# A mixture-of-experts convolution block: 256 columns of one copy move from ScalarE to GpSimd, and the router's bias moves from a GpSimd sum into a matmul

## The chip, the cores and the metric

The kernel runs on one core of a Trainium2 chip. A core has five engines that run beside each other, each taking its own instructions in order: TensorE (PE in the profile, its weight loads PEld), VectorE (DVE), ScalarE (ACT), GpSimd (POOL), and SyncE (SP), which here only issues transfers. They wait for each other by semaphores. The metric is the device time of one execution in microseconds (us). The kernel before takes 2488.29 us, the median of three runs (2487.68 to 2491.3).

## The reference

The input x has 32 images of 256 channels and 80 x 80 pixels, so 204,800 pixels ("tokens"). Everything is float32:

```
x_in   = silu(bn1(w1 @ x))                         # 256 -> 128 channels, 1x1
logits = tokens @ router_w.T + router_b            # 4 experts
probs  = softmax(logits); top 2 kept, renormalised -> wd[N, 4]
ye     = silu(ebn(tokens @ ew[e, :, :, 1, 1].T))   # 4 experts, 128 -> 128
out_moe= sum over e of ye[e] * wd[e]
out    = silu(bn3(w3 @ out_moe)) + x               # 128 -> 256, residual
```

## The kernel before

**Tiling.** The tokens are cut into 400 chunks of 512 columns. A chunk is held with channels on the 128 partitions; x has two blocks of 128 channels, so a chunk of x is 128 x 1024. Every product is made at nearly full precision by splitting each operand into a high part (rounded to the matmul's type, fp32r) and a low part (the rest): `product` (line 728) issues high x high, high x low and low x high.

**A chunk's way.** ScalarE rounds x to `x_hi` (`high_x`, line 444). GpSimd makes `x_lo` = x - x_hi (`split_x`, line 409). TensorE makes `ps_tok` from both (`conv`), ScalarE applies silu and makes `tok_hi`, VectorE makes `tok_lo` (line 646). TensorE then makes the four experts' `ps_y` (`expert`), ScalarE their silu (line 481), VectorE multiplies each by its gate (line 657) and adds them (line 671), ScalarE and VectorE split the sum (`mix_hi`, `mix_lo`), TensorE makes the output (`output`, two halves through the one buffer `ps_out`), ScalarE its silu (line 508), GpSimd adds x to it (`residual`, line 417), and ScalarE issues the store. 

**The router** works on pairs of chunks, so its steps run once in two chunks. TensorE makes the logits in two parts side by side (`router`, lines 757 and 759); VectorE turns them (`turn_logits`, line 596); GpSimd adds the two parts (`part_sums`, 347), adds the bias `rb` (`whole_logits`, 356) and makes all differences of two experts' logits (`differences`, 365). VectorE compares and counts (605, 613, 622), ScalarE makes signs (`flips`), GpSimd makes `sign` (376) and `signed` (385), VectorE sums `signed` to the gap of the two best (`gaps`, 631), ScalarE takes its tanh, GpSimd makes the weights (392, 402), and VectorE turns them (639). SyncE writes them to memory and reads them back spread over all partitions as `gates`.

**Order.** It is written out by hand. `run_steps` runs a step function for s from -10 on each engine; each engine's step names which chunk each operation works on at that step, the same in both kernels except where the diff shows it. The one of GpSimd is in lines 420 to 429, that of VectorE in lines 683 to 700, where `gaps(s + 4)` stands between `low_tokens(s + 7)` and `add(s - 1, 2)`. A pair therefore has two steps of GpSimd: one with the sum of the parts, the logits and the differences, and one with `sign`, `signed`, `turn_sign` and `weights`; both have one `x_lo` and one `residual`.

Of the kernel before, what the change touches and what calls it, by code (L numbers as in the profile page):

```python
# [5 lines left out]
P = 128  # L6
F32 = mybir.dt.float32
F32R = mybir.dt.float32r
BF16 = mybir.dt.bfloat16
ACT = mybir.ActivationFunctionType  # L10
ALU = mybir.AluOpType
# [4 lines left out]
CHUNK = 512  # L16

BLOCK = 32


QUARTERS = 4
HALF = CHUNK // 2
BLOCKS = HALF // BLOCK

X_CHUNKS = 16
OUT_CHUNKS = 5
TOK_SLOTS = 9
# [14 lines left out]

EARLY_CHUNKS = 4

TINY = 1.1754943508222875e-38


def moe_conv_kernel(
# [24 lines left out]
    E = router_w.shape[0]  # L73
# [16 lines left out]
    with ctx:  # L90
        def sb(name, shape, dt=F32):
            return ctx.enter_context(nc.sbuf_tensor(name, shape, dt))

        def sem(name):
            return ctx.enter_context(nc.semaphore(name))


        x_ring = sb("x_ring", [P, KC, X_CHUNKS * CHUNK])
        out_ring = sb("out_ring", [P, CO, OUT_CHUNKS * CHUNK])
        x_hi = sb("x_hi", [P, 2, KC, CHUNK], F32R)  # L100
        x_lo = sb("x_lo", [P, 2, KC, CHUNK], F32R)
        tok_hi = sb("tok_hi", [P, TOK_SLOTS, CHUNK], F32R)
# [26 lines left out]

        rb = sb("rb", [P, E])  # L130
        tie = sb("tie", [P, E, E])
        turned_logits = sb("turned_logits", [P, BLOCKS, BLOCK])
        G8 = [P, BLOCKS, E]
        part_sum = sb("part_sum", G8)
        diff = sb("diff", [P, BLOCKS, E, E])
# [44 lines left out]
        out_stored = [sem(f"out_stored{n}") for n in range(OUT_CHUNKS)]  # L180
        x_hi_made = sem("x_hi_made")
        x_lo_made = sem("x_lo_made")
        conv_done = sem("conv_done")
# [4 lines left out]
        logits_turned = sem("logits_turned")  # L188
        part_summed = sem("part_summed")
        logits_made = sem("logits_made")  # L190
# [39 lines left out]
        def exists(n):  # L230
            return 0 <= n < n_chunks

        def pair(n):
            return n // 2

        def starts_pair(n):
            return exists(n) and n % 2 == 0
# [10 lines left out]
        def moved(n, slots):  # L248

            return 16 * sum(len(parts_of(m)) for m in range(n % slots, n + 1, slots))  # L250

        def x_place(o):

            at = o % X_CHUNKS * CHUNK
            return slice(at, at + CHUNK)
# [12 lines left out]
        def _(sp):  # L268
# [7 lines left out]
            with nc.allow_non_contiguous_dma(reason="batch norm parameters, once"):  # L276
                for dst, bn1, ebn, bn3 in ((bn_v, bn1_v, ebn_v, bn3_v), (bn_g, bn1_g, ebn_g, bn3_g),
# [3 lines left out]
                    sp.dma_start(dst[:, 1 + E:NBN], bn3.rearrange("(j p) -> p j", p=P)).then_inc(params_in, 16)  # L281
            sp.dma_start(rb[:, :], router_b.rearrange("(a e) -> a e", a=1).to_broadcast([P, E])).then_inc(params_in, 16)
            sp.dma_start(w1_raw[:, :], w1).then_inc(params_in, 16)
# [46 lines left out]
        def _(pool):  # L330
# [4 lines left out]
            nc.gpsimd.memset(router_hi[:, :].bitcast(F32), 0.0).then_inc(consts_made, 1)  # L335
            pool.wait_ge(consts_made, 4)
            nc.gpsimd.affine_select(out=ident[:, :], in_=ident[:, :], compare_op=ALU.not_equal, fill=1.0, base=0,
# [4 lines left out]

            def part_sums(n):

                if starts_pair(n):
                    pool.wait_ge(logits_turned, pair(n) + 1)
                    nc.gpsimd.tensor_tensor(part_sum[:, :, :], turned_logits[:, :, 0:E],
                                            turned_logits[:, :, E:2 * E], ALU.add).then_inc(part_summed, 1)

            def whole_logits(n):  # L350

                if starts_pair(n):
                    pool.wait_ge(part_summed, pair(n) + 1)
                    if n >= 2:
                        pool.wait_ge(signed_made, pair(n))
                    nc.gpsimd.tensor_tensor(logits[:, :, :], part_sum[:, :, :],
                                            rb[:, :].unsqueeze(1).broadcast_to(G8), ALU.add).then_inc(logits_made, 1)

# [37 lines left out]
            def weights(n):  # L396

                if starts_pair(n):
                    pool.wait_ge(sign_turned, pair(n) + 1)
                    if n >= 2:  # L400
                        pool.wait_ge(gates_turned, pair(n))
                    nc.gpsimd.tensor_tensor(weight[:, :, :], turned_sign[:, :, :], half_in[:, :, :], ALU.add)\
                        .then_inc(weight_made, 1)

            def split_x(n):

                if exists(n):
                    pool.wait_ge(x_hi_made, n + 1)
                    nc.gpsimd.tensor_tensor(x_lo[:, n % 2], x_ring[:, :, x_place(n)], x_hi[:, n % 2].bitcast(F32),  # L409
                                            ALU.subtract).then_inc(x_lo_made, 1)  # L410
# [8 lines left out]

            def step(s):  # L420
                split_x(s + 9)
                part_sums(s + 6)
                whole_logits(s + 6)
                half_signs(s + 5)
                signed_logits(s + 5)
                differences(s + 6)
                residual(s - 3)
                turn_sign(s + 5)
                weights(s + 5)
# [4 lines left out]
        def _(act):  # L434
# [3 lines left out]
            def high_x(n):  # L438

                if exists(n):  # L440
                    act.wait_ge(x_loaded[n % X_CHUNKS], moved(n, X_CHUNKS))
                    if n >= 2:
                        act.wait_ge(conv_done, n - 1)
                    nc.scalar.activation(x_hi[:, n % 2], x_ring[:, :, x_place(n)], ACT.Copy).then_inc(x_hi_made, 1)  # L444

# [83 lines left out]
        def _(dve):  # L529
# [36 lines left out]
            for k in range(KC):  # L566
                split_weights(k, k)

            t = ROUTER_TURN
            turned = ps_y[:, t % 2, 0:E].unsqueeze(1).broadcast_to([P, QUARTERS, E])  # L570
            dve.wait_ge(consts_made, 6)
            dve.wait_ge(w_turned, t + 1)
# [17 lines left out]
            def turn_logits(n):  # L590

                if starts_pair(n):
                    dve.wait_ge(router_done, n + 2)
                    if n >= 2:
                        dve.wait_ge(part_summed, pair(n))
                    nc.vector.transpose(turned_logits[:, :, :].rearrange("p b c -> p (b c)"), ps_logits[:, 0:HALF])\  # L596
                        .then_inc(logits_turned, 1)
# [107 lines left out]
        def _(pe):  # L705
# [6 lines left out]

            pe.wait_ge(consts_made, 6)
            for k in range(KC):
# [31 lines left out]
            def router(n):  # L746


                if exists(n):
                    pe.wait_ge(tok_lo_made, n + 1)  # L750
                    if n % 2 == 0 and n >= 2:
                        pe.wait_ge(logits_turned, pair(n))
                    for part in range(2):
                        q = n % 2 * 2 + part
                        tokens = slice(part * HALF, (part + 1) * HALF)
                        weights = slice(q * P, (q + 1) * P)
                        nc.tensor.matmul(ps_logits[:, 0:HALF], router_both[:, weights],  # L757
                                         tok_hi[:, n % TOK_SLOTS, tokens], start=(q == 0), stop=False)
                        last = nc.tensor.matmul(ps_logits[:, 0:HALF], router_hi[:, weights],  # L759
                                                tok_lo[:, n % TOK_SLOTS, tokens], start=False,  # L760
                                                stop=(q == QUARTERS - 1))
                    last.then_inc(router_done, 1)
# [62 lines left out]
```

## Time and profile before

| | |
|---|---|
| median of 3 runs | 2488.29 us (2487.68 to 2491.3) |
| the profiled execution | 2490.71 us, of which the span of the profile is 2489.0 us |
| TensorE, VectorE, ScalarE, GpSimd busy in the span | 98%, 98%, 98%, 91% |
| x_lo (line 409) and residual (line 417), GpSimd | 400 of each, 2407 and 2408 ns |
| x_hi (line 444), ScalarE | 400, 1280 ns |
| granted clock of TensorE, mean | 0.999 |

How it is read: the instructions of one engine overlap in the records, since each is shown from its start of work to the acknowledgement of its last write, while the next one has begun. What an instruction costs its engine is therefore the distance from its start to the start of the next one; where the next one waits, that distance is longer. An engine that waits for less than the tail of its last instruction still counts as busy.

### The profile page before, as it was taken

How to read it: one execution, taken by the hardware profiler on the slowest of the kernel's cores; microseconds unless marked ns; L12 is line 12 of the kernel's file. 1: busy time of each engine (PE TensorE's matmuls, PEld its weight loads, DVE VectorE, ACT ScalarE, POOL GpSimd, SP SyncE). 2: the span in 40 equal slices, each digit the busy share in tenths (PEclk: the TensorE clock that was granted, in tenths of full speed). 3: DMA queues.
4: the chain of work that ended last, by engine and by line, in shares of the span. 5: the costliest groups of instructions: out<-in, count | busy, mean ns of one | idle time of the engine just before them, and what ended most of it. 6: DMA issues, size and time to landing. Idle time of an engine off the chain costs nothing.

```text
span 2489.0 us, 44108 instructions
## 1 busy us (share of the span) xinstructions
PE 2443.4 (98%) x11209; PEld 1965.2 (79%) x11209; DVE 2435.0 (98%) x4837; ACT 2435.5 (98%) x4403; POOL 2256.1 (91%) x2210
## 2 busy tenths in 40 slices
PE   4999999999999999999999999999999999999997
PEld 3788888888888888888888788888888888888885
DVE  4999999999999999999999999999999999999998
ACT  4999999999999999999999999999999999999997
POOL 4899999999999999999999999999999999999995
PEclk9999999999999999999999999999999999999999
DMA  6799999999999999999999999999999999999996
GB/s 231 285 345 350 351 349 349 346 343 348 349 353 350 347 350 346 344 349 350 350 347 353 345 344 350 344 351 354 346 346 352 344 349 346 346 356 345 347 334 238
DMA packets 317827, 847.69 MB, mean 341 GB/s; under 512 B 52484, under 2 KB 69256, under 8 KB 266376
## 3 DMA queue, kind: packets, MB, share of 16 engines
q1 hardware_dynamic: 204424, 635.13, 72.7%
q10 hardware_dynamic: 113152, 209.74, 22.3%
q8 instruction: 93, 1.52, 0.2%
q14 instruction: 158, 1.29, 0.1%
HBM read 631.79 MB, written 212.99 MB: 339 GB/s over the span
## 4 chain that ended last, share of the span: by engine, by line
PE 89%; DVE 6%; issue 3%; ACT 1%; SPq 0%; DMA 0%; POOLq 0%; ACTq 0%; DVEq 0%
PE ps_y L734 40%; PE ps_out L734 22%; PE ps_tok L734 20%; PE ps_logits L759 3%; PE ps_logits L757 3%; DVE ps_y L657 2%; DVE acc L671 2%; DVE tok_lo L646 1%; DVE acc L657 1%; ACT ps_y L481 0%; DVE mix_lo L677 0%; DVE turned_logits L596 0%; ACT tok_hi L459 0%; ACT out_ring L508 0%; ACT ps_tok L450 0%
## 5 line engine op out<-in xcount | busy, mean ns | idle before, releaser
L481 ACT ACTIVATE ps_y<-ps_y,shift 128x512 f32<-128x512 f32 x1600 | 1320.4, 901 | 4.5 <-PE ps_y L734 4.1
L409 POOL TENSOR_TENSOR x_lo<-x_ring,x_hi 128x1024 fp32r<-128x1024 f32 x400 | 962.6, 2407 | 21.4 <-ACT x_hi L444 21.4
L417 POOL TENSOR_TENSOR out_ring<-out_ring,x_ring 128x1024 f32<-128x1024 f32 x400 | 963.2, 2408 | 16.3 <-ACT out_ring L508 16.3
L657 DVE TENSOR_TENSOR ps_y<-ps_y,gates 128x512 f32<-128x512 f32 x1200 | 830.7, 692 | 2.1 <-ACT ps_y L481 2.0
L508 ACT ACTIVATE out_ring<-ps_out,shift 128x512 f32<-128x512 f32 x800 | 747.5, 934 | 4.2 <-PE ps_out L734 2.6
L734 PE MATMUL ps_y<-tok_hi,wT_hi 128*128 128x512 f32 x1600 | 627.6, 392 | 2.8 <-DVE mix_lo L677 2.5
L734 PE MATMUL ps_y<-tok_hi,wT_lo 128*128 128x512 f32 x1600 | 624.7, 390 | 0.0
L734 PE MATMUL ps_y<-tok_lo,wT_hi 128*128 128x512 f32 x1600 | 623.1, 389 | 0.0
L671 DVE TENSOR_TENSOR acc<-ps_y,acc 128x512 f32<-128x512 f32 x800 | 542.4, 678 | 0.7 <-issue 0.5
L444 ACT ACTIVATE x_hi<-x_ring 128x1024 fp32r<-128x1024 f32 x400 | 511.8, 1280 | 0.6 <-DMA x_ring<-in_x_dram 0.6
L450 ACT ACTIVATE ps_tok<-ps_tok,shift 128x512 f32<-128x512 f32 x400 | 364.2, 910 | 21.9 <-PE ps_tok L734 21.9
L734 PEld LDWEIGHTS ps_y<-tok_lo,wT_hi 128*128 128x128 f32 x1600 | 300.4, 188 | 65.6
L734 PEld LDWEIGHTS ps_y<-tok_hi,wT_hi 128*128 128x128 f32 x1600 | 300.9, 188 | 57.7 <-DVE mix_lo L677 6.5
L459 ACT ACTIVATE tok_hi<-ps_tok 128x512 fp32r<-128x512 f32 x400 | 346.0, 865 | 0.2
L734 PE MATMUL ps_out<-mix_hi,wT_hi 128*128 128x512 f32 x800 | 335.2, 419 | 5.1 <-ACT out_ring L508 3.4
L734 PEld LDWEIGHTS ps_y<-tok_hi,wT_lo 128*128 128x128 f32 x1600 | 301.2, 188 | 46.8
L491 ACT ACTIVATE mix_hi<-ps_y 128x512 fp32r<-128x512 f32 x400 | 333.0, 833 | 3.6 <-DVE ps_y L671 3.6
L734 PE MATMUL ps_tok<-x_hi,wT_hi 128*128 128x512 f32 x800 | 314.1, 393 | 11.2 <-DVE tok_lo L646 10.6
L734 PE MATMUL ps_out<-mix_lo,wT_hi 128*128 128x512 f32 x800 | 313.7, 392 | 0.0
L734 PE MATMUL ps_tok<-x_lo,wT_hi 128*128 128x512 f32 x800 | 313.2, 391 | 0.0
L734 PE MATMUL ps_tok<-x_hi,wT_lo 128*128 128x512 f32 x800 | 313.1, 391 | 0.0
L734 PE MATMUL ps_out<-mix_hi,wT_lo 128*128 128x512 f32 x800 | 313.0, 391 | 0.0
(63 smaller groups left out, 3605.5 us busy)
## 6 DMA issues: line engine op xcount, KB each, us to landing
gates<-gates_dram SPq DMA_DIRECT2D x400, 1024.0 KB, 7.0
x_ring<-in_x_dram SPq DMA_DIRECT2D x384, 512.0 KB, 8.4
out_dram<-out_ring ACTq DMA_DIRECT2D x384, 512.0 KB, 7.7
x_ring<-in_x_dram SPq DMA_DIRECT2D x32, 256.0 KB, 7.5
out_dram<-out_ring ACTq DMA_DIRECT2D x32, 256.0 KB, 6.9
gates_dram<-weight_T SPq DMA_DIRECT2D x200, 16.0 KB, 2.7
out_ring<-in_L_conv_ew_dram SPq DMA_DIRECT2D x1, 2304.0 KB, 10.8
w_raw<-in_L_conv_w_dram SPq DMA_DIRECT2D x2, 128.0 KB, 11.2
```

Source lines behind the costliest of these rows:

```text
L409: nc.gpsimd.tensor_tensor(x_lo[:, n % 2], x_ring[:, :, x_place(n)], x_hi[:, n % 2].bitcast(F32), ALU.subtract).then_inc(x_lo_made, 1)
L417: nc.gpsimd.tensor_tensor(out_ring[:, :, out_place(n)], out_ring[:, :, out_place(n)], x_ring[:, :, x_place(n)], ALU.add).then_inc(res_adde ...
L444: nc.scalar.activation(x_hi[:, n % 2], x_ring[:, :, x_place(n)], ACT.Copy).then_inc(x_hi_made, 1)
L450: nc.scalar.activation(ps_tok[:, :], ps_tok[:, :], ACT.Silu, bias=shift[:, 0:1]).then_inc(tok_silu, 1)
L459: nc.scalar.activation(tok_hi[:, n % TOK_SLOTS], ps_tok[:, :], ACT.Copy).then_inc(tok_hi_made, 1)
L481: nc.scalar.activation(ps_y[:, e], ps_y[:, e], ACT.Silu, bias=shift[:, 1 + e:2 + e])\
L491: nc.scalar.activation(mix_hi[:, n % 2], ps_y[:, E - 1], ACT.Copy).then_inc(mix_hi_made, 1)
L508: nc.scalar.activation(out_ring[:, j, out_place(n)], ps_out[:, :], ACT.Silu, bias=shift[:, 1 + E + j:2 + E + j]).then_inc(out_silu[j], 1)
L657: nc.vector.tensor_tensor(where.rearrange("p (b c) -> p b c", c=BLOCK), ps_y[:, e].rearrange("p (b c) -> p b c", c=BLOCK), gates[:, n % GA ...
L671: nc.vector.tensor_tensor(where, ps_y[:, e], acc[:, e - 1], ALU.add).then_inc(sum_made[e], 1)
L734: last = nc.tensor.matmul(where, w, v, start=(t == 0), stop=(t == len(terms) - 1))
L757: nc.tensor.matmul(ps_logits[:, 0:HALF], router_both[:, weights], tok_hi[:, n % TOK_SLOTS, tokens], start=(q == 0), stop=False)
```

## The change

ScalarE copies only the first 384 columns of each of the two channel blocks of `x_hi` (768 in all), and GpSimd a new instruction `high_x_rest` copies the last 128 of each (256 in all) directly ahead of `split_x`, which waits for both. The parts of the logits and the bias are no longer added in two GpSimd instructions but in one: the bias is put into `ps_logits` by a matmul that stands first in each pair's group. Its weights `bias_rows` hold the high part of the bias in row 0 and the low part in row 32, zeros between, and its moving operand is all ones; 33 rows are used. VectorE has three small instructions at the start that split the bias, GpSimd two more memsets.

```diff
+X_HIGH_REST = 128
...
-            def part_sums(n):
+            def whole_logits(n):
 
                 if starts_pair(n):
                     pool.wait_ge(logits_turned, pair(n) + 1)
-                    nc.gpsimd.tensor_tensor(part_sum[:, :, :], turned_logits[:, :, 0:E],
-                                            turned_logits[:, :, E:2 * E], ALU.add).then_inc(part_summed, 1)
-
-            def whole_logits(n):
-
-                if starts_pair(n):
-                    pool.wait_ge(part_summed, pair(n) + 1)
                     if n >= 2:
                         pool.wait_ge(signed_made, pair(n))
-                    nc.gpsimd.tensor_tensor(logits[:, :, :], part_sum[:, :, :],
-                                            rb[:, :].unsqueeze(1).broadcast_to(G8), ALU.add).then_inc(logits_made, 1)
+                    nc.gpsimd.tensor_tensor(logits[:, :, :], turned_logits[:, :, 0:E],
+                                            turned_logits[:, :, E:2 * E], ALU.add).then_inc(logits_made, 1)
...
+            def high_x_rest(n):
+
+                if exists(n):
+                    pool.wait_ge(x_loaded[n % X_CHUNKS], moved(n, X_CHUNKS))
+                    if n >= 2:
+                        pool.wait_ge(conv_done, n - 1)
+                    at = x_place(n).stop
+                    nc.gpsimd.tensor_copy(x_hi[:, n % 2, :, CHUNK - X_HIGH_REST:CHUNK],
+                                          x_ring[:, :, at - X_HIGH_REST:at]).then_inc(x_rest_made, 1)
+
             def split_x(n):
 
                 if exists(n):
+                    pool.wait_ge(x_rest_made, n + 1)
                     pool.wait_ge(x_hi_made, n + 1)
...
             def step(s):
+                high_x_rest(s + 9)
                 split_x(s + 9)
-                part_sums(s + 6)
                 whole_logits(s + 6)
...
-                    nc.scalar.activation(x_hi[:, n % 2], x_ring[:, :, x_place(n)], ACT.Copy).then_inc(x_hi_made, 1)
+                    at = x_place(n).start
+                    most = CHUNK - X_HIGH_REST
+                    nc.scalar.activation(x_hi[:, n % 2, :, 0:most], x_ring[:, :, at:at + most], ACT.Copy)\
+                        .then_inc(x_hi_made, 1)
...
+            nc.vector.tensor_copy(bias_hi[0:BLOCK + 1, :], bias_in[0:BLOCK + 1, :]).then_inc(bias_split, 1)
+            dve.wait_ge(bias_split, 1)
+            dve.wait_ge(consts_made, 8)
+            high = bias_rows[0:1, :].rearrange("p (q c) -> p q c", q=QUARTERS)[:, :, 0:E]
+            low = bias_rows[BLOCK:BLOCK + 1, :].rearrange("p (q c) -> p q c", q=QUARTERS)[:, :, 0:E]
+            nc.vector.tensor_copy(high, bias_in[0:1, :].unsqueeze(1).broadcast_to([1, QUARTERS, E])).then_inc(bias_split, 1)
+            nc.vector.tensor_tensor(low, bias_in[BLOCK:BLOCK + 1, :].unsqueeze(1).broadcast_to([1, QUARTERS, E]),
+                                    bias_hi[BLOCK:BLOCK + 1, :].bitcast(F32).unsqueeze(1).broadcast_to([1, QUARTERS, E]),
+                                    ALU.subtract).then_inc(bias_split, 1)
...
-                        dve.wait_ge(part_summed, pair(n))
+                        dve.wait_ge(logits_made, pair(n))
                     nc.vector.transpose(turned_logits[:, :, :].rearrange("p b c -> p (b c)"), ps_logits[:, 0:HALF])\
...
+                    if n % 2 == 0:
+                        if n == 0:
+                            pe.wait_ge(bias_split, 3)
+                        nc.tensor.matmul(ps_logits[:, 0:HALF], bias_rows[0:BLOCK + 1, :], ones[0:BLOCK + 1, :],
+                                         start=True, stop=False)
...
-                                         tok_hi[:, n % TOK_SLOTS, tokens], start=(q == 0), stop=False)
+                                         tok_hi[:, n % TOK_SLOTS, tokens], start=False, stop=False)
```

On GpSimd, in the steady part of the program, the instructions of one pair of chunks stood like this before (the names are those of the kernel; the number behind a name pair is partitions x elements):

```order
L347 TENSOR_TENSOR part_sum<-turned_logits 128x32
L356 TENSOR_TENSOR logits<-part_sum,rb 128x32
L365 TENSOR_TENSOR diff<-logits 128x128
L417 TENSOR_TENSOR out_ring<-out_ring,x_ring 128x2x512
L409 TENSOR_TENSOR x_lo<-x_ring,x_hi 128x1024
L376 TENSOR_TENSOR sign<-flip,half_in 128x32
L385 TENSOR_TENSOR signed<-sign,logits 128x32
L417 TENSOR_TENSOR out_ring<-out_ring,x_ring 128x2x512
L392 TENSOR_TENSOR turned_sign<-sign,tanh_gap 128x32
L402 TENSOR_TENSOR weight<-turned_sign,half_in 128x32
L409 TENSOR_TENSOR x_lo<-x_ring,x_hi 128x1024
```

And this is the same pair of chunks on GpSimd in the changed kernel; CAST is the new copy:

```order
L356 TENSOR_TENSOR logits<-turned_logits 128x32
L365 TENSOR_TENSOR diff<-logits 128x128
L428 TENSOR_TENSOR out_ring<-out_ring,x_ring 128x2x512
L412 CAST x_hi<-x_ring 128x2x128
L420 TENSOR_TENSOR x_lo<-x_ring,x_hi 128x1024
L376 TENSOR_TENSOR sign<-flip,half_in 128x32
L385 TENSOR_TENSOR signed<-sign,logits 128x32
L428 TENSOR_TENSOR out_ring<-out_ring,x_ring 128x2x512
L392 TENSOR_TENSOR turned_sign<-sign,tanh_gap 128x32
L402 TENSOR_TENSOR weight<-turned_sign,half_in 128x32
L412 CAST x_hi<-x_ring 128x2x128
L420 TENSOR_TENSOR x_lo<-x_ring,x_hi 128x1024
```

Ten GpSimd instructions of a pair stay as they were, `part_sum` is gone, and two copies came in, one of them between the turned logits and `signed`, the other behind `weight`.

On TensorE, the router of a pair's first chunk stands behind the last output matmul of the step; in the changed kernel it reads:

```order
L758 MATMUL ps_out<-mix_lo,wT_hi 128x512
L780 MATMUL ps_logits<-ones,bias_rows 128x256
L786 MATMUL ps_logits<-tok_hi,router_both 128x256
L788 MATMUL ps_logits<-tok_lo,router_hi 128x256
L786 MATMUL ps_logits<-tok_hi,router_both 128x256
L788 MATMUL ps_logits<-tok_lo,router_hi 128x256
L758 MATMUL ps_y<-tok_hi,wT_hi 128x512
```

The row of `bias_rows` is new; nothing else on TensorE changed its place.

## Rows read from the trace of the kernel before

**Rows 1.** Busy time by stretch: microseconds busy (instructions), granted clock, DMA share, GB/s.
```profile
600.00:1200.00 600.00, 599.97 (x2771) 484.74 (x2770) 598.25 (x1189) 600.00 (x1089) 557.55 (x546) 1.00 0.97 349
```

**Rows 2.** Timeline of GpSimd over one pair: start us, duration us, instruction [idle before].
```profile
1202.31 0.25 POOL L347 TENSOR_TENSOR part_sum<-turned_logits 128x32 f32<-128x32 f32 x1 [0.50 <-DVE turned_logits L596]
1202.64 0.24 POOL L356 TENSOR_TENSOR logits<-part_sum,rb 128x32 f32<-128x32 f32 x1
1202.95 0.40 POOL L365 TENSOR_TENSOR diff<-logits 128x128 f32<-128x128 f32 x1
1203.32 2.41 POOL L417 TENSOR_TENSOR out_ring<-out_ring,x_ring 128x1024 f32<-128x1024 f32 x1
1205.68 2.41 POOL L409 TENSOR_TENSOR x_lo<-x_ring,x_hi 128x1024 fp32r<-128x1024 f32 x1
1208.04 0.26 POOL L376 TENSOR_TENSOR sign<-flip,half_in 128x32 f32<-128x32 f32 x1
1208.38 0.25 POOL L385 TENSOR_TENSOR signed<-sign,logits 128x32 f32<-128x32 f32 x1
```

**Rows 3.** Timeline of VectorE, same pair, around the turned logits and the gap.
```profile
1201.79 0.44 DVE L596 STREAM_TRANSPOSE turned_logits<-ps_logits 128x256 f32<-128x256 f32 x1
1202.15 0.65 DVE L646 TENSOR_TENSOR tok_lo<-ps_tok,tok_hi 128x512 fp32r<-128x512 f32 x1
1202.73 0.67 DVE L671 TENSOR_TENSOR acc<-ps_y,acc 128x512 f32<-128x512 f32 x1
...
1207.43 0.69 DVE L657 TENSOR_TENSOR ps_y<-ps_y,gates 128x512 f32<-128x512 f32 x1
1208.03 0.68 DVE L646 TENSOR_TENSOR tok_lo<-ps_tok,tok_hi 128x512 fp32r<-128x512 f32 x1
1208.67 0.19 DVE L631 TENSOR_REDUCE gap<-signed 128x8 f32<-128x32 f32 x1
1208.77 0.68 DVE L671 TENSOR_TENSOR acc<-ps_y,acc 128x512 f32<-128x512 f32 x1
1209.40 0.70 DVE L657 TENSOR_TENSOR ps_y<-ps_y,gates 128x512 f32<-128x512 f32 x1
...
1213.92 0.44 DVE L596 STREAM_TRANSPOSE turned_logits<-ps_logits 128x256 f32<-128x256 f32 x1
```

**Rows 4.** Waits of all engines, totals: engine tile line, releaser, us, times, longest.
```profile
POOL part_sum L347 <- DVE turned_logits L596: 118.0, 198, 4.5
PEld ps_out L734 <- issue: 115.6, 398, 1.3
```

**Rows 5.** Instructions of line 347: durations ns min/median/max, first and last start us.
```profile
L347 POOL TENSOR_TENSOR part_sum<-turned_logits x200: 248/253/257, 37.1 to 2440.3; 128x32 f32<-128x32 f32 x100
```

**Rows 6.** Groups of instructions by form on GpSimd: busy us, mean ns of one.
```profile
L409 POOL TENSOR_TENSOR x_lo<-x_ring,x_hi 128x1024 fp32r<-128x1024 f32 x400 | 962.6, 2407 | 21.4 <-ACT x_hi L444 21.4
L334 POOL MEMSET router_both<- 128x640 f32 x1 | 0.6, 631 | 0.0
L337 POOL TENSOR_SCALAR_AFFINE_SELECT ident<-ident 128x128 f32<-128x128 f32 x1 | 0.3, 293 | 0.2 <-POOL router_hi L335 0.2
L340 POOL TENSOR_SCALAR_AFFINE_SELECT tie<-tie 128x16 f32<-128x16 f32 x1 | 0.2, 216 | 0.0
L332 POOL MEMSET ident<- 128x128 f32 x1 | 0.2, 204 | 0.3 <-POOLq L814 0.3
```

**Rows 7.** Timeline of ScalarE around one copy of x.
```profile
1203.02 1.27 ACT L444 ACTIVATE x_hi<-x_ring 128x1024 fp32r<-128x1024 f32 x1
1203.97 0.86 ACT L481 ACTIVATE ps_y<-ps_y,shift 128x512 f32<-128x512 f32 x1
```

**Rows 8.** Timeline of TensorE, two router matmuls of 256 columns.
```profile
1206.35 0.28 PE L757 MATMUL ps_logits<-tok_hi,router_both 128*128 128x256 f32 x1
1206.46 0.28 PE L759 MATMUL ps_logits<-tok_lo,router_hi 128*128 128x256 f32 x1
```

**Rows 9.** Timeline of VectorE in the setup, one of its small instructions.
```profile
19.20 0.17 DVE L573 CAST router_both<-ps_y 128x16 fp32r<-128x16 f32 x1
```

More of the change, by code:

```diff
@@ L128, in moe_conv_kernel @@
         shift = sb("shift", [P, NBN])
-        rb = sb("rb", [P, E])
+        bias_in = sb("bias_in", [P, E])
+        bias_hi = sb("bias_hi", [P, E], F32R)
+        bias_rows = sb("bias_rows", [P, P], F32R)
+        ones = sb("ones", [P, HALF], F32R)
         tie = sb("tie", [P, E, E])
@@ L133, in moe_conv_kernel @@
         G8 = [P, BLOCKS, E]
-        part_sum = sb("part_sum", G8)
         diff = sb("diff", [P, BLOCKS, E, E])
@@ L181, in moe_conv_kernel @@
         x_hi_made = sem("x_hi_made")
+        x_rest_made = sem("x_rest_made")
         x_lo_made = sem("x_lo_made")
@@ L188, in moe_conv_kernel @@
         logits_turned = sem("logits_turned")
-        part_summed = sem("part_summed")
+        bias_split = sem("bias_split")
         logits_made = sem("logits_made")
@@ L281, in _ @@
                     sp.dma_start(dst[:, 1 + E:NBN], bn3.rearrange("(j p) -> p j", p=P)).then_inc(params_in, 16)
-            sp.dma_start(rb[:, :], router_b.rearrange("(a e) -> a e", a=1).to_broadcast([P, E])).then_inc(params_in, 16)
+            sp.dma_start(bias_in[:, :], router_b.rearrange("(a e) -> a e", a=1).to_broadcast([P, E])).then_inc(params_in, 16)
             sp.dma_start(w1_raw[:, :], w1).then_inc(params_in, 16)
@@ L335, in _ @@
             nc.gpsimd.memset(router_hi[:, :].bitcast(F32), 0.0).then_inc(consts_made, 1)
-            pool.wait_ge(consts_made, 4)
+            nc.gpsimd.memset(bias_rows[:, :].bitcast(F32), 0.0).then_inc(consts_made, 1)
+            nc.gpsimd.memset(ones[:, :].bitcast(F32), 1.0).then_inc(consts_made, 1)
+            pool.wait_ge(consts_made, 6)
             nc.gpsimd.affine_select(out=ident[:, :], in_=ident[:, :], compare_op=ALU.not_equal, fill=1.0, base=0,
@@ L567, in _ @@
                 split_weights(k, k)
+            nc.vector.tensor_copy(bias_hi[0:BLOCK + 1, :], bias_in[0:BLOCK + 1, :]).then_inc(bias_split, 1)
[7 more added lines that the diff above has]
+                                    ALU.subtract).then_inc(bias_split, 1)
             t = ROUTER_TURN
             turned = ps_y[:, t % 2, 0:E].unsqueeze(1).broadcast_to([P, QUARTERS, E])
-            dve.wait_ge(consts_made, 6)
+            dve.wait_ge(consts_made, 8)
             dve.wait_ge(w_turned, t + 1)
@@ L711, in turn_weights @@
                 nc.tensor.transpose(ps_y[:, t % 2, 0:P], w_scaled[:, m], ident[:, :]).then_inc(w_turned, 1)
-            pe.wait_ge(consts_made, 6)
+            pe.wait_ge(consts_made, 8)
             for k in range(KC):
```

## The prediction

> **What bounds the kernel now.** I read the busy times first, then the waits, then the timelines of GpSimd and VectorE over one pair of chunks. The busy times [rows 1] say that TensorE, VectorE and ScalarE are all full: of 600 us in the middle 600.0, 598.3 and 600.0. That settles nothing, since a short wait hides in the tail of the instruction before it. GpSimd is the only engine with visible slack, 118.0 us before `part_sum` in 198 waits [rows 4], 0.60 us a pair. So I looked for what an engine waits for that the idle times don't show.
>
> The pace of a pair is 12.13 us, from one turned logits to the next (1201.79 to 1213.92) [rows 3]. Follow the gating data around that pair. VectorE turns the logits at 1201.79. GpSimd, which had waited for them, starts `part_sum` at 1202.31, `logits` at 1202.64, `diff` at 1202.95, then does a whole `residual` (1203.32) and a whole `x_lo` (1205.68) because they stand in its order, then `sign` at 1208.04 and `signed` at 1208.38, done at 1208.63 [rows 2]. VectorE starts `gap` at 1208.67, 0.04 us after that [rows 3]. It was held there: the `tok_lo` ahead of it began at 1208.03, 0.64 us before, while the other `tok_lo` of the pair let its successor start after 0.58 us (1202.15 to 1202.73). The pause is only 0.06 us and is covered in the records by the 0.68 us that `tok_lo` is shown to take, but it means that this chain is closed: turned logits, seven GpSimd instructions, gap, the rest of VectorE's work (5.25 us to 1213.92), turned logits again. It is the longest loop, 12.13 us. VectorE alone, without that pause and without the 0.03 us that it loses behind the gap (1208.77 to 1209.40 is 0.63, against 0.60 from 1207.43 to 1208.03), needs 12.04 us. That is the floor under the change.
>
> **The change, part by part.** All per pair of chunks.
>
> ScalarE. The copy of 1024 columns costs its engine 0.95 us (1203.02 to 1203.97) [rows 7]. A quarter fewer columns saves at most a quarter of it, 0.24; with a fixed part in it about 0.21. Twice a pair that is 0.42 us. But ScalarE is not on the loop above except through the 0.03 us behind the gap, so I credit 0.02 us, between 0 and 0.03.
>
> GpSimd, removed. One of two dependent sums goes. The distance from `logits` to `diff` is 0.31 us [rows 2]; that hop leaves the loop: -0.31.
>
> GpSimd, added. Two copies of 256 columns, each waited for by the `x_lo` right behind it. One is behind `weight`, ahead of the point at which GpSimd waits for the turned logits, so it eats slack. The other is between `residual` and `x_lo`, on the loop. A dependent GpSimd instruction starts 0.08 us after the end of the one before (`part_sum` ends at 1202.56, `logits` starts at 1202.64), so each adds its duration C plus 0.08. The trace has no GpSimd copy; the nearest rows [rows 6] are: memset, which reads nothing, 204 ns for 128 columns and 631 for 640, so 0.83 ns a column, 0.31 us for 256; affine select, one input and one output, 216 ns for 16 columns and 293 for 128, 0.69 ns a column, 0.38 us for 256; `diff`, two broadcast inputs, 0.40 us for 128 columns against 0.25 for the 32 of `part_sum` [rows 2], 1.56 ns a column, 0.60 us; and `x_lo`, two full inputs, 2407 for 1024, 2.17 a column, 0.74 us. A copy has one input as the select has, so I take C = 0.39 us, and keep 0.31 and 0.74 as ends. Below 0.31 nothing in the trace reaches.
>
> The Trainium skill (GPSIMD Engine Reference, Engine selection) says that one-input work on GpSimd runs at roughly line rate while two-input work is about twice as slow as VectorE; at its 1.2 GHz the 256 columns would be 0.21 us, and with a fixed part of 0.18 us (253 ns less 32 columns at 2.17) an estimate of 0.40, so the trace's select agrees. The same page (side-by-side cycle accounting) gives 1.8 cycles an element as the best of a plain loop, an estimate of 0.38 + 0.18 = 0.57 us; by that the copy would be a rival's, below.
>
> The loop then is 12.13 - 0.31 + 0.39 + 0.08 - 0.02 = 12.27 us, +0.14. VectorE's wait before the gap grows from 0.06 to about 0.2 us, and everything behind it in VectorE's order (the sum and product of two experts, with them TensorE's next experts) is late by as much. The loop breaks even at C = 0.23 us.
>
> GpSimd as an engine. Its work is 12.13 less the wait of 0.60, 11.53; less the hop, 11.22; plus 2 x (C + 0.08): 11.38 + 2C. With C = 0.39 it is 12.16, still 0.11 below the loop, so a small wait for the turned logits stays. Above C of about 0.5 GpSimd itself sets the pace.
>
> TensorE. The matmul of the bias has 256 columns like the router's, 0.11 us each from start to start [rows 8]. The trace shows no matmul of 33 rows; between nothing and twice that, I take 0.11. It lies in the 115.6 us that TensorE waits ahead of `ps_out` in 398 waits [rows 4], 0.58 us a pair. Priced at nothing; with that cover gone it would be 200 x 0.11 = 22 us. No DMA is added or moved, and the queues of SyncE see the same instructions.
>
> Setup. VectorE gets three instructions of the kind of this row (0.17 us [rows 9]), the later two behind a wait for the first, ahead of the first product; about 0.6 us, counted as +1. The two memsets of GpSimd are of the kind of the 0.2 and 0.6 us in [rows 6], and VectorE gets to the router's weights only at 19.2 us [rows 9].
>
> Sum. The router ran from 37.1 to 2440.3 us [rows 5], 199 distances; I count 197 at the steady pace. 197 x 0.14 = 27.6, plus 1: +29 us. The profiled execution took 2490.71 us, so 2519.5; it was 2.4 above the median of the runs, so 2517 us, 1.2% slower.
>
> **Rivals.**
>
> *The copy is slow and GpSimd becomes the bound.* With C as `diff` would have it, 0.60 us, GpSimd needs 11.38 + 1.20 = 12.58 us, +0.45, 197 x 0.45 = 89: about 2578 us (2631 with 0.74: 12.86, +0.73, 144). For it: a copy that also rounds may not be as quick as a select, and GpSimd's arithmetic here is slow. Against it: both one-input rows stay under 1 ns a column.
>
> *ScalarE is the bound and its relief passes through.* ScalarE is busy 600.00 of 600 us [rows 1]; if its fullness paced the pair, the 0.42 us would be given back until VectorE's floor of 12.04 holds: -0.09 x 197 = -18, plus the setup's 1, about 2472 us. It decides only if the loop over GpSimd doesn't get longer, C + 0.08 under 0.31, so a copy of under 0.23 us, or if the gap's 0.04 us behind `signed` is chance. Against it: no row on GpSimd is that quick, and the hold before the gap. The Trainium skill (Perfetto Trace Analysis, Identifying the Most-Contended Engine) says to take the engine with the highest occupancy as the one to relieve first; by that rule this rival would be the likeliest. The trace gives ScalarE and TensorE the same occupancy to 0.03 us, so occupancy alone doesn't tell them apart.
>
> *The terms cancel.* A copy of 0.25 us, or one whose start overlaps `residual` more than I allow, leaves the loop within 0.02 us of 12.13: within 5 us of before.
>
> **How the numbers follow.** The forecast (C from 0.31 to about 0.5, the loop through `signed` and the gap): 0.62, by itself 2501 (C 0.31: +0.06, 12 us and the setup's 1) to 2540 (C 0.5: +0.25). The slow copy: 0.15. ScalarE's relief: 0.15. Cancelled: 0.08. A measurement of this kernel tells no change to about 0.2%, 5 us. Faster 0.15, same 0.08, slower 0.77. The range takes in the forecast whole, most of the cancelled case and some of both others: 2484 to 2566.
>
> **What would show it.** In the profile after: the copy on GpSimd at 0.38 to 0.40 us, with `x_lo` starting 0.08 us behind its end; the pair at 12.27 us; `gap` still 0.04 us behind the end of `signed`, and the `tok_lo` ahead of it 0.75 to 0.8 us long from start to start, where it was 0.64; GpSimd's wait for the turned logits down from 118 us to 20 or 30; ScalarE with visible idle time. It would be wrong if `gap` starts directly behind `tok_lo` (then the loop isn't what paces), if the wait for the turned logits is gone (GpSimd is the bound), or if the pair falls under 12.13 us.

## The result, and the profile after

The changed kernel takes 2537.14 us (median of 4 runs, 2536.69 to 2538.95) against 2488.07 us before: 1.0196 times as long, 95% interval 1.0183 to 1.0209. Slower was forecast, and the time lies in the range, but 49 us were lost where 29 were forecast, and the runs below show that the loop, ScalarE's relief and the bias matmul were all sized wrong.

The page of the profile after: the head, and the busy times.

```profile
span 2535.4 us, 45512 instructions
PE 2489.8 (98%) x11409; PEld 2015.2 (79%) x11409; DVE 2429.8 (96%) x4840; ACT 2401.5 (95%) x4403; POOL 2358.9 (93%) x2412
```

TensorE alone kept its 98%; ScalarE and VectorE, 98% before, have fallen behind. Next the waits of the kernel after (engine, what it was to do, for whom, us in total, times, longest), with rows like [rows 4]:

```profile
ACT ps_y L495 <- PE ps_y L758: 75.6, 199, 1.1
PEld ps_logits L780 <- issue: 70.2, 199, 0.4
POOL logits L356 <- DVE turned_logits L620: 47.3, 191, 4.4
PEld ps_out L758 <- issue: 8.2, 12, 1.6
```

GpSimd's wait for the turned logits fell from 118.0 to 47.3 us. ScalarE now waits for TensorE once in each pair of chunks. The 115.6 us ahead of `ps_out`, which were to cover the bias matmul, are down to 8.2, and 70.2 stand ahead of the bias matmul itself. Both are waits of the weight loads (PEld), which run beside the matmuls, so they aren't free time of the matmuls. The timeline of TensorE in the kernel after, around one bias matmul (line 780), tells why:

```profile
1215.14 0.39 PE L758 MATMUL ps_out<-mix_hi,wT_lo 128*128 128x512 f32 x1
1215.37 0.39 PE L758 MATMUL ps_out<-mix_lo,wT_hi 128*128 128x512 f32 x1
1215.68 0.38 PE L780 MATMUL ps_logits<-ones,bias_rows 33*128 33x256 f32 x1
1215.99 0.39 PE L786 MATMUL ps_logits<-tok_hi,router_both 128*128 128x256 f32 x1
1216.22 0.28 PE L788 MATMUL ps_logits<-tok_lo,router_hi 128*128 128x256 f32 x1
1216.34 0.28 PE L786 MATMUL ps_logits<-tok_hi,router_both 128*128 128x256 f32 x1
```

Read the distances of the starts. The bias matmul needs 0.31 us where a full matmul of 256 columns needs 0.11 [rows 8]; the `ps_out` matmul ahead of it takes 0.31 in place of 0.23, and the router matmul behind it 0.23 in place of 0.11. That is 0.31 + 0.08 + 0.12 = 0.51 us a pair for one small matmul.

And GpSimd in the kernel after, one pair; compare [rows 2]:

```profile
1211.41 0.25 POOL L356 TENSOR_TENSOR logits<-turned_logits 128x32 f32<-128x32 f32 x1 [0.19 <-DVE turned_logits L620]
1211.74 0.40 POOL L365 TENSOR_TENSOR diff<-logits 128x128 f32<-128x128 f32 x1
1212.10 2.41 POOL L428 TENSOR_TENSOR out_ring<-out_ring,x_ring 128x1024 f32<-128x1024 f32 x1
1214.44 0.40 POOL L412 CAST x_hi<-x_ring 128x256 fp32r<-128x256 f32 x1
1214.92 2.40 POOL L420 TENSOR_TENSOR x_lo<-x_ring,x_hi 128x1024 fp32r<-128x1024 f32 x1
...
1217.61 0.26 POOL L385 TENSOR_TENSOR signed<-sign,logits 128x32 f32<-128x32 f32 x1
...
1223.77 0.25 POOL L356 TENSOR_TENSOR logits<-turned_logits 128x32 f32<-128x32 f32 x1 [0.19 <-DVE turned_logits L620]
```

The copy takes 0.40 us, and `x_lo` starts 0.08 us behind its end. The pair is 12.36 us long (1211.41 to 1223.77), where 12.13 was before and 12.27 forecast. VectorE in the kernel after, the same pair [rows 3]:

```profile
1217.11 0.67 DVE L670 TENSOR_TENSOR tok_lo<-ps_tok,tok_hi 128x512 fp32r<-128x512 f32 x1
1217.90 0.19 DVE L655 TENSOR_REDUCE gap<-signed 128x8 f32<-128x32 f32 x1
1218.00 0.68 DVE L695 TENSOR_TENSOR acc<-ps_y,acc 128x512 f32<-128x512 f32 x1
1218.83 0.70 DVE L681 TENSOR_TENSOR ps_y<-ps_y,gates 128x512 f32<-128x512 f32 x1 [0.15 <-ACT ps_y L495]
```

`gap` is held for `signed` as forecast, 0.79 us behind the start of `tok_lo`. But behind it stands a wait that was not forecast: 0.83 us to the next product, in place of 0.60, for ScalarE's silu, and ScalarE waits for TensorE. So two things hold VectorE, and the question was which of them the time went to.

### The profile page after: what moved, and what is told of

It is laid out like the page before. It is cut to its first block, busy times and chain, and to the rows that moved or that the text cites. A ratio compares the mean times of both kernels' runs of the same rounds, so it can differ in the third digit from the quotient of the medians.

```text
span 2535.4 us, 45512 instructions
## 1 busy us (share of the span) xinstructions
PE 2489.8 (98%) x11409; PEld 2015.2 (79%) x11409; DVE 2429.8 (96%) x4840; ACT 2401.5 (95%) x4403; POOL 2358.9 (93%) x2412
## 4 chain that ended last, share of the span: by engine, by line
PE 96%; DVE 2%; issue 1%; ACT 0%; SPq 0%; POOL 0%; DMA 0%; POOLq 0%; DVEq 0%
PE ps_y L758 42%; PE ps_tok L758 21%; PE ps_out L758 21%; PE ps_logits L786 5%; PE ps_logits L788 4%; PE ps_logits L780 2%; DVE ps_y L681 0%; DVE acc L695 0%; DVE acc L681 0%; DVE mix_lo L701 0%; DVE w_scaled L568 0%; POOL x_lo L420 0%; DMA rw_raw<-in_L_conv_router_w_dram 0%; POOLq L92 0%; DVE bn_r L561 0%
## 5 line engine op out<-in xcount | busy, mean ns | idle before, releaser
L495 ACT ACTIVATE ps_y<-ps_y,shift 128x512 f32<-128x512 f32 x1600 | 1069.3, 669 | 81.5 <-PE ps_y L758 75.6
L420 POOL TENSOR_TENSOR x_lo<-x_ring,x_hi 128x1024 fp32r<-128x1024 f32 x400 | 960.9, 2402 | 43.0 <-ACT x_hi L457 11.4
L522 ACT ACTIVATE out_ring<-ps_out,shift 128x512 f32<-128x512 f32 x800 | 568.6, 711 | 6.1 <-PE ps_out L758 3.6
L457 ACT ACTIVATE x_hi<-x_ring 128x768 fp32r<-128x768 f32 x400 | 335.9, 840 | 0.8 <-DMA x_ring<-in_x_dram 0.8
L758 PE MATMUL ps_out<-mix_hi,wT_hi 128*128 128x512 f32 x800 | 312.8, 391 | 4.4 <-ACT out_ring L522 3.1
L464 ACT ACTIVATE ps_tok<-ps_tok,shift 128x512 f32<-128x512 f32 x400 | 273.0, 682 | 21.7 <-PE ps_tok L758 21.6
L695 DVE TENSOR_TENSOR ps_y<-ps_y,acc 128x512 f32<-128x512 f32 x400 | 278.4, 696 | 7.0
L670 DVE TENSOR_TENSOR tok_lo<-ps_tok,tok_hi 128x512 fp32r<-128x512 f32 x400 | 265.5, 664 | 10.1 <-ACT tok_hi L473 10.1
```

Source lines behind the costliest of these rows:

```text
L457: nc.scalar.activation(x_hi[:, n % 2, :, 0:most], x_ring[:, :, at:at + most], ACT.Copy)\
L464: nc.scalar.activation(ps_tok[:, :], ps_tok[:, :], ACT.Silu, bias=shift[:, 0:1]).then_inc(tok_silu, 1)
L495: nc.scalar.activation(ps_y[:, e], ps_y[:, e], ACT.Silu, bias=shift[:, 1 + e:2 + e])\
L522: nc.scalar.activation(out_ring[:, j, out_place(n)], ps_out[:, :], ACT.Silu, bias=shift[:, 1 + E + j:2 + E + j]).then_inc(out_silu[j], 1)
L670: nc.vector.tensor_tensor(tok_lo[:, n % TOK_SLOTS], ps_tok[:, :], tok_hi[:, n % TOK_SLOTS].bitcast(F32), ALU.subtract)\
L695: nc.vector.tensor_tensor(where, ps_y[:, e], acc[:, e - 1], ALU.add).then_inc(sum_made[e], 1)
```

## The experiments

All are measured against the kernel before on the same chip; a ratio has its 95% interval. "The loop" is the one of the prediction: turned logits, GpSimd's instructions up to `signed`, gap, the rest of VectorE's order.

### 1. The bias matmul over all 128 rows

```diff
-nc.tensor.matmul(ps_logits[:, 0:HALF], bias_rows[0:BLOCK + 1, :], ones[0:BLOCK + 1, :],
+nc.tensor.matmul(ps_logits[:, 0:HALF], bias_rows[:, :], ones[:, :],
```

> The changed kernel with the bias matmul over all 128 rows in place of 33 (the rows added are zeros). Theory TensorE: in the changed kernel the 33-row matmul takes TensorE 0.51 us a pair (0.31 to the next start, and 0.09 and 0.11 more at its two neighbours), which fills TensorE and sets the pair at 12.37 us; with 128 rows it costs about 0.12 like its neighbours, TensorE gets room, and the pair falls to the loop over GpSimd, 11.90 + 0.40 = 12.30 us: about 2522 us. Theory loop: the GpSimd loop alone sets the pace and TensorE's long matmul only fills time that it has: 12.37 and 2537 us as before.

Measured: 2498.99 us, 1.0032 times before (1.002 to 1.0044). 38 of the 49 us are gone (41 by the two ratios, 1.0196 and 1.0032), by a matmul that has more rows. TensorE in this run:

```profile
1209.33 0.39 PE L758 MATMUL ps_out<-mix_lo,wT_hi 128*128 128x512 f32 x1
1209.56 0.28 PE L780 MATMUL ps_logits<-ones,bias_rows 128*128 128x256 f32 x1
1209.67 0.28 PE L786 MATMUL ps_logits<-tok_hi,router_both 128*128 128x256 f32 x1
1209.79 0.28 PE L788 MATMUL ps_logits<-tok_lo,router_hi 128*128 128x256 f32 x1
```

The three distances are 0.23, 0.11 and 0.12: the matmul costs the 0.11 us forecast for it and slows no neighbour. The theory on TensorE holds in kind. But the pair was to stop at 12.30 us, at the loop. GpSimd's timeline of this run has a start of `logits` at each end of the pair, with no wait ahead of either:

```profile
1206.09 0.26 POOL L356 TENSOR_TENSOR logits<-turned_logits 128x32 f32<-128x32 f32 x1
...
1212.32 0.25 POOL L385 TENSOR_TENSOR signed<-sign,logits 128x32 f32<-128x32 f32 x1
...
1218.26 0.25 POOL L356 TENSOR_TENSOR logits<-turned_logits 128x32 f32<-128x32 f32 x1
```

12.17 us, and its wait for the turned logits is down to 11.4 us in 5 waits of the start. GpSimd is simply full: the prediction's own sum for it, 11.38 + 2C, gives 12.18 with the measured C of 0.40. The loop must be shorter than the prediction had it. VectorE in the same run:

```profile
1200.44 0.19 DVE L655 TENSOR_REDUCE gap<-signed 128x8 f32<-128x32 f32 x1 [0.18 <-POOL signed L385]
...
1205.56 0.44 DVE L620 STREAM_TRANSPOSE turned_logits<-ps_logits 128x256 f32<-128x256 f32 x1
```

From the gap to the next turned logits 5.12 us, where 5.25 was read off the kernel before [rows 3]. The 5.25 held 0.13 us more, none of it shown as idle. Part of it can be named in the kernel before:

```profile
1211.18 0.90 ACT L491 ACTIVATE mix_hi<-ps_y 128x512 fp32r<-128x512 f32 x1
```

```profile
1211.94 0.20 DVE L639 STREAM_TRANSPOSE weight_T<-weight 128x32 f32<-128x32 f32 x1
1212.11 0.69 DVE L677 TENSOR_TENSOR mix_lo<-ps_y,mix_hi 128x512 fp32r<-128x512 f32 x1
```

ScalarE's `mix_hi` ends at 1212.08 and VectorE's `mix_lo` starts 0.03 us later, 0.17 behind the instruction ahead of it; in the run with 128 rows, where `mix_hi` is done long before, that distance is 0.12. So VectorE waited 0.05 us for ScalarE there, under the tail of its last instruction, and 0.03 more before the product at 1209.40 [rows 3]. The rest, about 0.05, has no name. The loop of the changed kernel is therefore 0.13 shorter than the sum had it: 0.52 from the turned logits to `logits`, 6.20 on to `signed` (1211.41 to 1217.61 above), 0.29 to the gap and 5.12, 12.13 us. The prediction had 12.27. That is only 0.05 below GpSimd's 12.18, so the time of this run hardly parts the two; what names GpSimd is that it doesn't wait for the turned logits.

### 2. The copy back on ScalarE, the 33-row matmul kept

```diff
-                high_x_rest(s + 9)
...
-                    pool.wait_ge(x_rest_made, n + 1)
...
-                    most = CHUNK - X_HIGH_REST
+                    most = CHUNK
```

> The changed kernel with all 1024 columns of x_hi copied by ScalarE again, GpSimd copying none; the 33-row bias matmul stays. Theory TensorE: TensorE stays full at 12.35 to 12.37 us a pair, so 2530 to 2537 us, although the loop over GpSimd falls to 11.82 us. Theory loop: VectorE's floor of 12.04 us holds: about 2472 us.

Measured: 2545.27 us, 1.0217 (1.0201 to 1.0232). With the copy gone from GpSimd (its wait for the turned logits is 202.1 us, 1 us a pair, so the loop is open) the kernel is no faster. The times are 8 us apart, the ratios only 5, and their intervals overlap. The edit also gives ScalarE its 0.42 us a pair back, so it changes two things; but a pair takes 12.42 us here (mean between 600 and 2200 us), 0.4 above ScalarE's work, which experiment 3 counts as 11.98. TensorE's work is 12.39, as counted in the last part. So TensorE sets the pace of the changed kernel, and the loop through the copy doesn't set its 2537 us. That it came out above the 2530 to 2537 expected fits two engines that are nearly full and wait for each other in turn, but that reason was not tested.

### 3. Both: full rows, no copy on GpSimd

The edits of 1 and 2 together. What remains is one GpSimd sum fewer and a harmless matmul.

> Both of the above: bias matmul over 128 rows, no copy on GpSimd. What is left of the change is that GpSimd's second sum is gone. Both theories: the loop over GpSimd is 11.82 us, VectorE's floor of 12.04 and ScalarE's 11.95 us are above it, TensorE needs 11.95: a pair of 12.04 to 12.10 us, 2470 to 2482 us, faster than before. If ScalarE and not the loop paced the kernel before, the time stays at that of before, 2488 us, since ScalarE does all that it did.

Measured: 2490.64 us, 1.0001 (0.9992 to 1.001). The loop is 0.31 us shorter than before, GpSimd's wait is 174.6 us, and nothing is gained. This decides against the prediction's first step: the loop did not set the pace of the kernel before. The 0.11 us that the matmul adds to TensorE cost nothing either. ScalarE's timeline in this run:

```profile
1206.15 0.96 ACT L520 ACTIVATE out_ring<-ps_out,shift 128x512 f32<-128x512 f32 x1
1206.72 1.52 ACT L493 ACTIVATE ps_y<-ps_y,shift 128x512 f32<-128x512 f32 x2
1207.97 1.24 ACT L455 ACTIVATE x_hi<-x_ring 128x1024 fp32r<-128x1024 f32 x1
1208.92 0.39 ACT L487 ACTIVATE tanh_gap<-gap 128x8 f32<-128x8 f32 x1
1209.02 0.84 ACT L493 ACTIVATE ps_y<-ps_y,shift 128x512 f32<-128x512 f32 x1
1209.59 0.88 ACT L520 ACTIVATE out_ring<-ps_out,shift 128x512 f32<-128x512 f32 x1
1210.16 0.80 ACT L503 ACTIVATE mix_hi<-ps_y 128x512 fp32r<-128x512 f32 x1
1210.64 0.86 ACT L462 ACTIVATE ps_tok<-ps_tok,shift 128x512 f32<-128x512 f32 x1
```

A silu costs 0.57 us from start to start, `mix_hi` 0.48, `x_hi` 0.95, the tanh 0.10. Fourteen silus, four copies of 0.48, two of 0.95, the tanh and a like small one of 0.08 make 11.98 us of a pair of 12.14. The rest is in places like the two silus at 1206.72, which take 1.25 us in place of 1.14: short waits, of which the records show none. What ends them was not found; that they are waits for TensorE is a guess.

### 4. The copy alone

The kernel before with `high_x_rest` and ScalarE's 768 columns; both sums on GpSimd, no bias matmul.

```diff
             def step(s):
+                high_x_rest(s + 9)
                 split_x(s + 9)
                 part_sums(s + 6)
                 whole_logits(s + 6)
```

> The kernel before with the copy of 256 columns moved to GpSimd, and nothing else: both sums on GpSimd, no bias matmul. TensorE is as before, so this shows what the copy costs by itself. If the loop through signed and the gap paces: 12.13 + 0.40 + 0.08 = 12.61 us a pair, about 2488 + 197 x 0.47 = 2581 us. If GpSimd's total work paces: 11.53 + 2 x 0.48 = 12.49 us, 2559 us. If ScalarE paced before: faster than 2488 unless GpSimd is full, so 2559 us again.

Measured: 2557.16 us, 1.0267 (1.0253 to 1.0281), on the 2559 of GpSimd's total work. The pair is 12.49 us in its timeline:

```profile
1197.08 0.27 POOL L350 TENSOR_TENSOR part_sum<-turned_logits 128x32 f32<-128x32 f32 x1
1209.57 0.25 POOL L350 TENSOR_TENSOR part_sum<-turned_logits 128x32 f32<-128x32 f32 x1
```

The loop with the smaller 5.12 would be 12.48 here, so this run tells only that the 12.61 of the prediction's loop was too long; it doesn't part the loop from GpSimd's total. It also shows what the removed sum is worth: with the copies, 0.32 us of GpSimd's time a pair (12.49 against 12.17), 2557 against 2499.

### 5. ScalarE relieved, nothing added

```diff
+            nc.gpsimd.memset(x_hi[:, :, :, CHUNK - X_HIGH_REST:CHUNK].bitcast(F32), 0.0).then_inc(consts_made, 1)
...
-                    nc.scalar.activation(x_hi[:, n % 2], x_ring[:, :, x_place(n)], ACT.Copy).then_inc(x_hi_made, 1)
+                    nc.scalar.activation(x_hi[:, n % 2, :, 0:most], x_ring[:, :, at:at + most], ACT.Copy)\
+                        .then_inc(x_hi_made, 1)
```

> The kernel before with ScalarE copying only 768 of the 1024 columns of x_hi; the other 256 columns are never copied (they are set to zero once at the start), so the output differs there. Nothing is added to GpSimd or TensorE. Theory ScalarE: ScalarE (11.95 us of work a pair, with its handshakes 12.14) paced the kernel before, not the loop over GpSimd; relieved of 0.42 us the pair falls until VectorE or the loop over GpSimd stops it. The part of VectorE's order behind the gap took only 5.12 us in rows128, so the loop is 0.52 + 6.07 + 0.29 + 5.12 = 12.00 us: 12.00 to 12.05, about 2464 to 2473 us. Theory loop (of the prediction): the loop of 12.13 us paces, relief gives at most 0.03 us a pair: 2482 to 2488 us.

Measured: 2464.6 us, 0.9893 (0.988 to 0.9907): 26 us faster, where the prediction's step allowed 0.03 us a pair, 6 us. ScalarE, with its short waits, paced the kernel before. VectorE of this run shows where it stops now:

```profile
1200.54 0.44 DVE L602 STREAM_TRANSPOSE turned_logits<-ps_logits 128x256 f32<-128x256 f32 x1
...
1206.76 0.68 DVE L652 TENSOR_TENSOR tok_lo<-ps_tok,tok_hi 128x512 fp32r<-128x512 f32 x1
1207.42 0.19 DVE L637 TENSOR_REDUCE gap<-signed 128x8 f32<-128x32 f32 x1
...
1212.54 0.44 DVE L602 STREAM_TRANSPOSE turned_logits<-ps_logits 128x256 f32<-128x256 f32 x1
```

A pair of 12.00 us, with the gap held (0.66 behind `tok_lo`, 0.58 without a wait) and 5.12 us behind it: exactly the loop of 0.52 + 6.07 + 0.29 + 5.12. The loop is real; it was second in line, 0.13 us below ScalarE.

### 6. One copy of the two, off the loop and on it

Both with the matmul of 128 rows; GpSimd copies its 256 columns for one chunk of each pair only. Off the loop it is the chunk with n % 2 == 1, whose copy stands behind `weight`; on the loop n % 2 == 0, whose copy stands ahead of `x_lo` and `sign`.

```diff
-                if exists(n):
+                if exists(n) and n % 2 == 1:
                     pool.wait_ge(x_loaded[n % X_CHUNKS], moved(n, X_CHUNKS))
...
-                    most = CHUNK - X_HIGH_REST
+                    most = CHUNK - X_HIGH_REST if n % 2 == 1 else CHUNK
```

> The changed kernel with the bias matmul over 128 rows, and GpSimd copying its 256 columns only for every second chunk, the one whose copy stands behind weight and ahead of the turned logits; ScalarE copies all 1024 of the other chunk. ScalarE needs 11.95 - 0.21 = 11.74 us a pair, GpSimd 11.38 - 0.16 + 0.48 = 11.70 or so, TensorE 11.95, VectorE about 11.9 to 12.0. Theory ScalarE: 12.00 to 12.08 us, 2464 to 2480 us, faster than both kernels. Theory loop as in the prediction: the loop is 11.82, VectorE's floor 12.04, so 2472 too; but by that theory rows128_no_copy should have been there already.

> As copy_off_loop, but the copy is made for the other chunk of each pair, where it stands between the differences and signed. Loads of the engines are the same. Theory ScalarE with the loop sized by rows128: the loop is 12.15 us here and 11.67 there, so 12.15 us, 2490 to 2498 us, slower than copy_off_loop by 15 to 25 us. If only the engines' total work counts and the loop never binds: the same as copy_off_loop.

Measured: off the loop 2463.37 us, 0.9888 (0.9874 to 0.9901); on it 2492.77 us, 1.0007 (0.9998 to 1.0016). The same instructions in the same numbers, 29 us apart by place alone. First and last start of `logits` in the two, off the loop first:

```profile
L356 POOL TENSOR_TENSOR logits<-turned_logits x200: 244/253/257, 38.4 to 2412.1; 128x32 f32<-128x32 f32 x100
```

```profile
L356 POOL TENSOR_TENSOR logits<-turned_logits x200: 251/253/258, 37.3 to 2441.4; 128x32 f32<-128x32 f32 x100
```

Over 199 distances that is 11.93 and 12.08 us a pair, where the kernel before has 12.08 [rows 5]. These means take in the quicker start and end; between 600 and 2200 us it is 11.99 and 12.15, on the expected 12.15 for the loop. On the loop, VectorE is held as the loop says:

```profile
1208.15 0.67 DVE L671 TENSOR_TENSOR tok_lo<-ps_tok,tok_hi 128x512 fp32r<-128x512 f32 x1
1208.96 0.19 DVE L656 TENSOR_REDUCE gap<-signed 128x8 f32<-128x32 f32 x1
```

Of the 0.81 us between the two, 0.23 are wait. The run off the loop is the fastest kernel of the study that computes everything, and beats both the kernel before and the changed one. What stops it at 11.99 was not tested; TensorE's sum with the bias matmul is the same, 11.88 + 0.11.

### 7. 64 rows

```diff
-bias_rows[0:BLOCK + 1, :], ones[0:BLOCK + 1, :],
+bias_rows[0:64, :], ones[0:64, :],
```

> The changed kernel with 64 rows in the bias matmul in place of 33. If any matmul that doesn't fill the 128 rows makes TensorE change its setup, its start to start stays at 0.31 us with 0.09 and 0.11 at the neighbours, and the time at 2537 us. If the odd count of 33 is what costs, it falls to about 0.12 and the time to 2499 us as with 128 rows.

Measured once: 2536.97 us, with the bias matmul shown at 381 ns as with 33 rows. So it is not the odd count of 33. That it is the incomplete use of the 128 rows fits both counts; why it costs this was not settled.

### 8. Off the loop, without the bias matmul

The kernel before, both sums on GpSimd, and the one copy off the loop: the edit of experiment 4 with the condition of experiment 6.

```diff
+                if exists(n) and n % 2 == 1:
```

> The kernel before (both sums on GpSimd, no bias matmul) with the copy of 256 columns moved to GpSimd for every second chunk, the one off the loop. GpSimd's work is 11.53 + 0.48 = 12.01 us a pair, the loop 12.00, ScalarE 11.74, TensorE 11.84. If the sizes so far hold: 12.01 to 12.06 us, 2464 to 2475 us, so most of what copy_off_loop gained comes from ScalarE's relief and none from the bias matmul. If the missing sum is what made room in copy_off_loop: 12.10 us or more, 2483 us or more.

Measured: 2467.26 us, 0.9915 (0.9902 to 0.9929). The gain is 21.5 us against its own kernel before, where the run off the loop of experiment 6 had 27.4: about four fifths of it come without the bias matmul and with both sums. The 12.01 us of GpSimd's work were expected to be the limit, and it waits for the turned logits only 12.3 us in all.

### 9. The gap later in VectorE's order

```diff
-                gaps(s + 4)
                 add(s - 1, 2)
                 mul(s - 1, 3)
+                gaps(s + 4)
```

> The kernel before with VectorE's gap moved two instructions later, behind the product of expert 3, where VectorE pauses for its own result. This takes the GpSimd loop's wait off VectorE and changes no engine's work. Theory ScalarE: ScalarE paced the kernel before, so nothing is gained: 2486 to 2492 us, or a little slower if its tanh now waits for the later gap. Theory of the prediction, that the loop paced it: down to 12.04 us or below, 2470 us.

The second run has the edit above on the kernel of experiment 8, and a smaller copy:

```diff
-X_HIGH_REST = 128
+X_HIGH_REST = 64
```

> off_loop_both_sums with 128 columns in place of 256, and gap_later's order. GpSimd 11.53 + 0.29 + 0.08 = 11.90 us, ScalarE 11.85, VectorE 11.9, TensorE 11.84, and the loop of 12.00 us is loosened. If the loads are all that is left: 11.92 to 12.0 us, 2448 to 2463 us, at or below the best so far. If ScalarE's handshakes with TensorE (0.18 us over its work in the kernel before) stay in full: 12.03 us, 2468 us or more.

Measured: on the kernel before 2488.06 us, 0.9998 (0.9988 to 1.0007); with the small copy 2486.67 us, 0.9991 (0.9982 to 1.0). Neither parts the theories: ScalarE's tanh waits for the later gap, and in the first run starts 1.09 us behind the start of the full copy ahead of it, in place of 0.95. In the second the trace shows what that costs:

```profile
1207.64 1.10 ACT L462 ACTIVATE x_hi<-x_ring 128x896 fp32r<-128x896 f32 x1
1208.72 0.21 ACT L494 ACTIVATE tanh_gap<-gap 128x8 f32<-128x8 f32 x1
```

1.08 us from the start of a copy of 896 columns to the tanh; 1024 need 0.95 [rows 7]. More than 0.13 us of ScalarE's time goes into the new wait, on the engine that has none to give. The second run lies far above the 2463 us that the loads alone would allow; it is among the "2468 us or more" of the other expectation, but not for the reason given there. The order's change was priced on VectorE alone, and the tanh that reads the gap was left out.

## Why the prediction was right and wrong

**The direction held, and the range.** The reason given for the size did not: the loop named as the pace set it in neither kernel, and the term that decided was priced at nothing. That the time fell into a range of 82 us is luck as far as the reasoning goes.

**"It is the longest loop, 12.13 us"** failed. The wait of 0.06 us before the gap was real, and the loop closed, but a loop that fits the period is not yet the one that sets it: its last part, 5.25 us of VectorE, held 0.13 us that it can do without, at least 0.08 of them waits for ScalarE. Shortened by 0.31 us (experiment 3) it gained nothing. The loop was 12.00 us long, and ScalarE, with 11.98 us of work and its short waits, set 12.14. With it the floor of 12.04 us fell as well: 12.00 was reached.

**ScalarE's relief, credited with 0.02 us**, was worth 26 us by itself (experiment 5). The rival in which ScalarE is the bound had the right engine for the kernel before. Its condition, a copy under 0.23 us, was derived from the loop of 12.13; with the loop at 12.00 and ScalarE at 12.14 it would have been 0.37, still just under the 0.40 measured. By the Trainium skill's rule of taking the busiest engine first (Perfetto Trace Analysis, Identifying the Most-Contended Engine) ScalarE stood there with 600.00 of 600 us, and VectorE with 598.25. The rule doesn't measure TensorE by its matmul time, so the tie with TensorE that the prediction saw doesn't count against it. For the kernel before, the measurement sides with the rule, by a thin margin: over the whole span ScalarE has 2435.5 us and VectorE 2435.0.

**The copy's duration** was right: 0.40 us against 0.39, with 0.08 behind it. It agrees with the estimate of 0.40 worked out from the line rate in the Trainium skill (GPSIMD Engine Reference, Engine selection), and not with the estimate of 0.57 from the slower loop of the same page.

**GpSimd's sum**, 11.38 + 2C, was right and is what rows128 ran at: 12.17 against 12.18. It lay below the loop by the prediction's count and so was not taken as the pace. When TensorE is put right, GpSimd with both copies is the limit, 0.05 us above the loop: +9 us against before.

**The bias matmul, 0.11 us under a cover of 0.58**, is the term that was mis-sized most: 0.51 us, above the upper bound of twice 0.11 that was set. A bound from nothing to twice the nearest row was a guess at a form that the trace didn't have. TensorE's 48 matmuls at 0.228 and 8 at 0.117 make 11.88 us; with 0.51 more they make 12.39, and 12.36 was measured. The cover was wrong as well: by the prediction's 0.58 us even 0.51 would have cost nothing. The 115.6 us behind it are waits of the weight loads; the matmuls' own starts leave 12.13 - 11.88 = 0.25 us a pair, which covers 0.11 and not 0.51. Experiment 1 gives this step 38 of the 49 us.

So in place of the forecast's +29 us for the loop, GpSimd's side and the relief together cost 9 once TensorE has room, and +38 that were priced at nothing came from TensorE. These shares depend on the order in which the parts are taken: the 33 rows cost 38 us with the copy on GpSimd (2537 against 2499) and 55 without (2545 against 2491). The total came into the range by two errors of opposite sign.

**The signs to look for**: the copy, the 0.08 us, the gap 0.04 us behind the end of `signed` and the longer hold of it (0.79 us) all came, though GpSimd didn't decide the time. GpSimd's wait was 47 us, not 20 or 30; the pair 12.36, not 12.27. ScalarE's idle time came too, 75.6 us, but it waited for TensorE. The pair's 12.36 was the hint that something else paced; none of the three signs that the prediction named for being wrong appeared.

## What to carry to other kernels

When three engines are full to a percent, a closed loop of waits that adds up to the period isn't proof that it sets the period. Each stretch of it has to be laid against the same stretch at its shortest, since waits of 0.05 us hide in the tails of the instructions. Move work onto an engine with slack only at the place in its order where that slack is; the same copy cost 29 us more at the other place of the pair. And a matmul that leaves part of the rows unused is to be measured before it is priced, or padded with zeros to 128.

## What the runs showed of the hardware

A matmul of 256 columns in fp32r took TensorE 0.31 us from start to start with 33 rows and 0.11 with 128, and made the full matmul ahead of it 0.08 and the one behind it 0.12 us longer; with 64 rows its duration was the same 381 ns as with 33, where 128 rows show 279. A GpSimd copy of 256 float32 columns that also rounds took 0.40 us, near what the affine select's rows gave (0.38) and far from the two-input rate (0.74). A wait need not show as idle time: VectorE's `mix_lo` started 0.17 us behind the small transposition ahead of it when it waited for ScalarE, and 0.12 when it didn't (experiment 1), with no idle time shown in either.
